# Eight matmuls of 64 rows by 32 columns in place of two of 64 by 128 in the maxima of an attention stage

## The chip, the cores and the metric

The kernel runs on one core of a Trainium2 chip. The metric is the device time of one execution in microseconds (us). Each kernel is run several times and the median counts; one execution of each is taken by the hardware profiler, and its trace is what is read here. The engines are named as in the profile: PE (TensorE matmuls), PEld (TensorE weight loads), DVE (VectorE), ACT (ScalarE), POOL (GpSimd), SP (SyncE, which issues DMAs).

## The reference

A tower of one layer on 8 sequences of 1024 tokens of width 128: an embedding with a softmax over 64 clusters, an attention of 8 heads of width 16, and a routed feed-forward layer of 64 experts, top 2, with a capacity of 128. The change is in the attention:

```
q = _ln(silu(xn) @ w_q + b_q) * 128 ** -0.5        # normed, with gain and shift
k = _ln(silu(xn) @ w_k + b_k)
v = silu(xn) @ w_v + b_v
w = softmax(einsum('bhid,bhjd->bhij', qh, kh), axis=-1)
o = einsum('bhij,bhjd->bhid', w, vh)
out = silu(o) @ w_o + b_o
```

## The kernel before

Three stages run one after the other: `embed` writes q and k as sums of bf16 parts and v as fp32 rows to memory, `attend` does the attention, and `finish` does the output projection and the feed-forward layer. The diff touches `attend` alone.

`attend` goes through the 8 batches in four pairs. A pair has 64 steps (`PAIR`); a step is one tile of 128 keys against 512 queries (one of two halves) for the four heads of one group. Each of q and k is stacked in parts on the rows of one tile, so that one matmul gives a score at nearly fp32 precision: `qs` and `ks` have 99 rows, 96 of products and 3 for the negative maximum of each query, so that the exponential needs no other subtraction. Those maxima must be known earlier. They come from a coarser product with four of the six terms, 64 rows. `qd` and `kd` hold a second copy of these rows on partitions 64 to 127, so that the two halves of the keys can go through the upper and lower rows of the array.

A **unit of maxima** is 128 queries of one head against all 1024 keys: a matmul on rows 0 to 63 (L993) writes 512 scores into the first bank of a `psM` buffer, and one on rows 64 to 127 (L995) writes the other 512 into the second bank and counts up `max_scored`. VectorE reduces both banks to the negative maximum (L1089) and counts up `max_free`; there are two `psM` buffers (`MRING`). When the 16 maxima of a set are done, POOL splits them into bf16 parts (L891 to L897), VectorE transposes them (L1080), and SP places them in the rows of `qs` (L917), some 13 steps before they are needed (`LEAD`).

**Scores** (L1012) are four matmuls for each head, one for each strip of 32 keys, so that each writes 32 partitions of one of three `psS` buffers (`SRING`). ScalarE takes the exponential of each (L1064) and counts up `score_free`. **Values** (L1026) are added for four heads, each in a strip of 17 columns at partition 32 times the head, in fp32, which takes two passes: eight matmuls.

Each engine works through its own list, in the order in which the Python loops write it. TensorE's order in a step is written in `pair`: scores of heads 0 and 1, a unit of maxima that is 13 steps ahead, scores of heads 2 and 3, another unit, and the values of the step before. Ahead of the first step stand 26 units alone, and the last 13 steps have no units. Semaphore waits stand ahead of each unit (`max_free`), of the scores of each head (`score_free`: the exponential three heads earlier) and of the values.

Three lines of `embed` are used for comparison: the matmuls of L700 (128 rows, 128 columns), L669 (64 rows, 128 columns) and L657 (128 rows, 64 columns) with L715 (128 rows, 128 columns), all in fp32.

Of the kernel before, what the change touches and what calls it, by code (L numbers as in the profile page):

```python
# [25 lines left out]
P = 128  # L26
# [19 lines left out]
BANK = 512  # L46
# [7 lines left out]
PEAK_ROWS = HD * PEAK_TERMS  # L54
# [7 lines left out]
HP = 32  # L62
# [738 lines left out]
def attend(nc, qk_parts, v_rows, o_cols, inv_l, h_rows, stacks, maxima, stores, inputs):  # L801
# [7 lines left out]
    SRING, MRING, PRING = 3, 2, 4  # L809
    HTILES = TOKT // HALVES  # L810
# [6 lines left out]
    with ctx:  # L817
# [3 lines left out]
        def ps(name, shape):  # L821
            return ctx.enter_context(nc.psum_tensor(name, shape, F32))

        def sem(name):
            return ctx.enter_context(nc.semaphore("b_" + name))
# [4 lines left out]
        qs, ks, qd, kd = ([i[name] for i in into] for name in ("qs", "ks", "qd", "kd"))  # L830
# [7 lines left out]
        psM = [ps(f"psM{i}", [P, HALVES, BANK]) for i in range(MRING)]  # L838
# [9 lines left out]
        max_scored = sem("max_scored")  # L848
# [10 lines left out]
        with nc.Block() as block:  # L859
            @block.sync  # L860
            def _(sp):
                preset(sp, score_free, 1)
                preset(sp, prob_free, PRING)
                preset(sp, max_free, MRING)
                preset(sp, max_t_done, 2)
                preset(sp, out_free, 1)
                for i in range(2):
                    preset(sp, o_stored[i], 16)
# [9 lines left out]
        def place(step):  # L878

            g = step // STEPS  # L880
            return g, (g // GROUPS) % 2, g % GROUPS, step % STEPS // TOKT, step % TOKT

        with nc.Block() as block:
# [95 lines left out]
            @block.tensor  # L979
            def _(pe):  # L980
                def find_max(p, step):

                    g, buf, gb, half, _ = place(step)
                    if step % STEPS == 0:

                        pe.wait_ge(loaded[buf][gb], (p + 1 + step // PAIR) * 16 * GROUP_LOADS)
                    for m in range(M_STEP):
                        unit = step % TOKT * M_STEP + m
                        hh = GH * gb + unit // HTILES
                        at = half * BANK + unit % HTILES * P  # L990
                        count = step * M_STEP + m
                        pe.wait_ge(max_free, p * PAIR * M_STEP + count + 1)
                        nc.tensor.matmul(psM[count % MRING][:, 0, :], qs[buf][0:PEAK_ROWS, half, hh, unit % HTILES * P:(unit % HTILES + 1) * P],  # L993
                                         ks[buf][0:PEAK_ROWS, hh, 0:BANK], start=True, stop=True)
                        nc.tensor.matmul(psM[count % MRING][:, 1, :], qd[buf][PEAK_ROWS:P, hh, at:at + P],  # L995
                                         kd[buf][PEAK_ROWS:P, hh, :], start=True, stop=True).then_inc(max_scored, 1)
                        yield

                def score(p, step, heads):
                    g, buf, gb, half, tile = place(step)  # L1000
                    if step % TOKT == 0 and heads[0] == 0:
                        e = step // TOKT

                        if e % (SETS // 2) == 0:
                            pe.wait_ge(cleared[buf], 1)
                        pe.wait_ge(max_loaded[e % 2], (p * (SETS // 2) + e // 2 + 1) * 16 * PLACES)
                    for hh in heads:
                        unit = step * GH + hh

                        pe.wait_ge(score_free, p * PAIR * GH + 1 + max(unit - SRING + 1, 0))  # L1010
                        for q in range(P // HP):
                            last = nc.tensor.matmul(psS[unit % SRING][q * HP:(q + 1) * HP, :],  # L1012
                                                    ks[buf][0:ROWS, GH * gb + hh, tile * P + q * HP:tile * P + (q + 1) * HP],
                                                    qs[buf][0:ROWS, half, GH * gb + hh, :], start=True, stop=True)
                        last.then_inc(scored, 1)

                def add_values(p, step):
                    g, buf, gb, _, tile = place(step)

                    if step % (PAIR // 2) == 0:  # L1020
                        pe.wait_ge(v_loaded[buf], (p + 1) * 16)
                    pe.wait_ge(score_free, p * PAIR * GH + (step + 1) * GH + 1)
                    if tile == 0:
                        pe.wait_ge(out_free, p * (PAIR // TOKT) + step // TOKT + 1)
                    for hh in range(GH):
                        last_mm = nc.tensor.matmul(psO[HP * hh:HP * hh + VW, :], vs[buf][:, tile, GH * gb + hh, :],  # L1026
                                                   prob[step % PRING][:, hh, :], start=tile == 0, stop=tile == TOKT - 1)
                    last_mm.then_inc(prob_free, 1)

                def pair(p, last):  # L1030
                    for step in range(PAIR):
                        ahead = step + LEAD
                        units = find_max(p, ahead) if not (last and ahead >= PAIR) else iter(())
                        score(p, step, (0, 1))
                        next(units, None)
                        score(p, step, (2, 3))
                        next(units, None)
                        if step:
                            add_values(p, step - 1)
                    add_values(p, PAIR - 1)  # L1040

                pe.wait_ge(out_cleared, 1)
                for step in range(LEAD):
                    for _ in find_max(0, step):
                        pass
                for p in range(PAIRS):
                    pair(p, p == PAIRS - 1)
# [551 lines left out]
```

## Time and profile before

| | |
|---|---|
| median of 3 runs | 1218.09 us (1213.06 to 1218.91) |
| profiled execution | 1214.78 us, its span 1213.0 us |
| TensorE's mean granted clock | 0.915 |
| busy: PE, DVE, ACT, POOL | 1021.1 us (84%), 984.6 us (81%), 761.1 us (63%), 222.4 us (18%) |

Times in rows are from the start of the span. A row of the timeline merges like instructions that follow each other: start, length, engine, line, operation, output and inputs, rows by columns of the array, shapes, count; in brackets the engine's idle time before and what ended it. "issue" is idle time in which the engine waited for nothing that the profile shows. Matmuls are pipelined and their ends are modelled, so their starts are read rather than their lengths.

### The profile page before, as it was taken

To read this page: it belongs to the slowest core of one execution; us is meant where nothing else is said; L and a number is where in the kernel's file an instruction comes from. 1 tells how busy PE (TensorE), PEld (TensorE's weight loads), DVE (VectorE), ACT (ScalarE), POOL (GpSimd) and SP (SyncE) were. 2 spreads that over 40 slices of the span, in tenths; PEclk is the share of its full clock that TensorE was granted. 3 is DMA by queue.
4 is the path that set the end of the run, shared out by engine and by line. 5 is a ranking of instruction groups with operands and counts; after the bars stand their busy time and mean duration, and the time that the engine had idled before them with its cause. 6 is when DMAs were issued, how large, how long until landed. Compare 5 with 4: busy or idle time off the path is not lost. (4 is left out here: it accounts for less than half of the span.)

```text
span 1213.0 us, 24549 instructions
## 1 busy us (share of the span) xinstructions
PE 1021.1 (84%) x9072; PEld 448.6 (37%) x9072; DVE 984.6 (81%) x2004; ACT 761.1 (63%) x1414; POOL 222.4 (18%) x321
## 2 busy tenths in 40 slices
PE   0585673727999999999999999999999858898878
PEld 0564563601222222222222222222222225857566
DVE  4579798868888888888888888888898338879794
ACT  0357565723777777777777777777777844251432
POOL 6776857330000000000000000000000002202020
PEclk9976676756999999999999999999999987989899
DMA  3232947893473553644636546454400231313011
GB/s 70 68 103 88 206 122 89 162 221 38 61 104 51 77 88 53 86 76 68 97 50 85 80 68 79 68 85 62 75 19 18 65 122 55 105 52 98 23 35 36
DMA packets 92058, 97.25 MB, mean 80 GB/s; under 512 B 26289, under 2 KB 64758, under 8 KB 91958
## 3 DMA queue, kind: packets, MB, share of 16 engines
q1 hardware_dynamic: 80950, 86.46, 38.7%
q0 software_dynamic: 2560, 5.25, 3.3%
q10 hardware_dynamic: 8448, 4.20, 1.1%
q8 instruction: 64, 1.05, 0.4%
q14 instruction: 36, 0.29, 0.1%
HBM read 61.36 MB, written 34.08 MB: 79 GB/s over the span
## 5 line engine op out<-in xcount | busy, mean ns | idle before, releaser
L1089 DVE TENSOR_REDUCE b_neg_max<-psM 128x1 f32<-128x1024 f32 x512 | 603.1, 1219 | 83.6 <-PE psM L995 83.6
L1064 ACT ACTIVATE prob<-psS 128x512 f32<-128x512 f32 x1024 | 528.5, 605 | 173.4 <-PE psS L1012 173.4
L1012 PE MATMUL psS<-qs,ks 99*32 99x512 bf16 x4096 | 337.7, 386 | 11.0 <-ACT prob L1064 4.9
L1026 PE MATMUL psO<-prob,vs 128*17 128x512 f32 x2048 | 268.6, 598 | 0.2 <-ACT prob L1064 0.2
L993 PE MATMUL psM<-ks,qs 64*128 64x512 bf16 x512 | 204.3, 399 | 29.8 <-PEq L859 15.0
L1012 PEld LDWEIGHTS psS<-qs,ks 99*32 99x32 bf16 x4096 | 111.2, 95 | 282.2 <-ACT prob L1064 211.2
L995 PE MATMUL psM<-kd,qd 64*128 64x512 bf16 x512 | 204.3, 399 | 0.0
L891 POOL CAST mpart<-b_neg_max 128x16 bf16<-128x16 f32 x32 | 6.3, 196 | 650.5 <-DVE b_neg_max L1089 642.4
L993 PEld LDWEIGHTS psM<-ks,qs 64*128 64x128 bf16 x512 | 47.5, 93 | 202.9 <-issue 145.3
L326 POOL DMA_INDIRECT emb<-in_table,idx x80 | 80.4, 1005 | 34.0 <-issue 18.0
L1285 ACT ACTIVATE y_t<-c_psT 128x512 f32<-128x512 f32 x16 | 9.6, 597 | 87.6 <-PE c_psT L1345 87.6
L1377 PEld LDWEIGHTS c_psT<-w_sb,hid 128*128 128x128 f32 x512 | 59.7, 192 | 0.5
L1377 PE MATMUL c_psT<-w_sb,hid 128*128 128x128 f32 x512 | 59.7, 275 | 0.0
L1026 PEld LDWEIGHTS psO<-prob,vs 128*17 128x17 f32 x2048 | 35.3, 95 | 58.7 <-ACT prob L1064 55.5
L679 PE MATMUL a_psA<-ident,inv_in 128*128 128x128 f32 x64 | 15.6, 426 | 45.8 <-DVE inv_in L447 42.5
L1259 POOL TENSOR_TENSOR c_rstd<-c_var_eps,neg_half 128x4 f32<-128x4 f32 x16 | 16.3, 1053 | 182.9 <-DVE c_var_eps L1444 182.9
L1367 PE MATMUL c_psF<-y_t,w_sb 128*128 128x512 f32 x64 | 40.0, 711 | 11.0 <-ACT hid L1297 11.0
L995 PEld LDWEIGHTS psM<-kd,qd 64*128 64x128 bf16 x512 | 47.5, 93 | 0.0
L657 PE MATMUL a_psA<-ident,expo 128*64 128x128 f32 x64 | 10.8, 326 | 37.3 <-ACT expo L560 32.5
L439 DVE TENSOR_SCALAR o_in<-h,a_mv,a_rs 128x128 f32<-128x128 f32 x64 | 36.6, 648 | 1.1 <-POOL a_rs L343 1.0
L595 ACT ACTIVATE qk<-qk,k_offset,a_rs 128x128 f32<-128x128 f32 x64 | 25.7, 481 | 18.3 <-DVE k_offset L472 18.3
L1410 DVE SCALAR_TENSOR_TENSOR half_o<-o_in,inv_in 128x512 f32<-128x512 f32 x16 | 10.0, 682 | 32.7 <-PEq L1210 32.7
(132 smaller groups left out, 1134.3 us busy)
## 6 DMA issues: line engine op xcount, KB each, us to landing
qk_parts<-qk_part SPq DMA_DIRECT2D x48, 256.0 KB, 4.0
qs<-qk_parts SPq DMA_DIRECT2D x192, 64.0 KB, 4.4
ks<-qk_parts SPq DMA_DIRECT2D x96, 128.0 KB, 5.1
qd<-qk_parts SPq DMA_DIRECT2D x64, 128.0 KB, 4.6
o_cols<-ot SPq DMA_DIRECT2D x32, 256.0 KB, 6.5
qs<-mpart_t SPq DMA_DIRECT2D x384, 1.0 KB, 1.7
v_rows<-vrow SPq DMA_DIRECT2D x16, 272.0 KB, 11.7
vs<-v_rows SPq DMA_DIRECT2D x8, 544.0 KB, 7.0
```

The source lines that it names most:

```text
L326: nc.gpsimd.indirect_dma_start(out=emb[w][:, t, :], out_offset=None, in_=table, in_offset=bass.IndirectOffsetOnAxis(ap=idx[w][:, t:t + 1], ...
L439: last = nc.vector.tensor_scalar(xn[w][:, t, :], h[w][:, t, :], mv[w][:, t, 0:1], rs[w][:, t:t + 1], ALU.subtract, ALU.mult)
L595: last = nc.scalar.activation(qk[w][:, t, 1, :], qk[w][:, t, 1, :], ACT.Identity, bias=k_offset[w][:, t:t + 1], scale=rs3[w][:, 2 * t + 1: ...
L993: nc.tensor.matmul(psM[count % MRING][:, 0, :], qs[buf][0:PEAK_ROWS, half, hh, unit % HTILES * P:(unit % HTILES + 1) * P], ks[buf][0:PEAK_ ...
L995: nc.tensor.matmul(psM[count % MRING][:, 1, :], qd[buf][PEAK_ROWS:P, hh, at:at + P], kd[buf][PEAK_ROWS:P, hh, :], start=True, stop=True).t ...
L1012: last = nc.tensor.matmul(psS[unit % SRING][q * HP:(q + 1) * HP, :], ks[buf][0:ROWS, GH * gb + hh, tile * P + q * HP:tile * P + (q + 1) * HP],
L1026: last_mm = nc.tensor.matmul(psO[HP * hh:HP * hh + VW, :], vs[buf][:, tile, GH * gb + hh, :], prob[step % PRING][:, hh, :], start=tile == ...
L1064: nc.scalar.activation(prob[step % PRING][:, hh, :], psS[unit % SRING][:, :], ACT.Exp).then_inc(score_free, 1)
L1089: nc.vector.tensor_reduce(neg_max[e % 2][:, unit:unit + 1], psM[count % MRING][:, :, :], AX.XY, ALU.max, negate=True).then_inc(max_free, 1)
L1259: nc.gpsimd.tensor_tensor(rstd[w][:, :], var_eps[w][:, :], c["neg_half"][:, 0:TILES], ALU.pow).then_inc(rstd_done, 1)
L1367: nc.tensor.matmul(dst, c["w1"][:, k * P:(k + 1) * P], y_t[w][:, :], start=True, stop=True).then_inc(up_done, 1)
L1377: last = nc.tensor.matmul(psT[w][:, 1, t * DIM:(t + 1) * DIM], hid[w][:, k, t * P:(t + 1) * P], c["w2"][:, k, :], start=False, stop=t == T ...
```

## The change

A unit of maxima keeps its two halves of the rows, its buffer, its waits and its one count at the end. The 128 queries, which were the 128 columns of one weight load, are divided into four strips of 32; each strip has its own load and its own matmul in each half of the rows, and writes its 32 partitions of the same two banks. Two matmuls and two loads become eight and eight.

```
-                        nc.tensor.matmul(psM[count % MRING][:, 0, :], qs[buf][0:PEAK_ROWS, half, hh, unit % HTILES * P:(unit % HTILES + 1) * P],
-                                         ks[buf][0:PEAK_ROWS, hh, 0:BANK], start=True, stop=True)
-                        nc.tensor.matmul(psM[count % MRING][:, 1, :], qd[buf][PEAK_ROWS:P, hh, at:at + P],
-                                         kd[buf][PEAK_ROWS:P, hh, :], start=True, stop=True).then_inc(max_scored, 1)
+                        for q in range(P // HP):
+                            strip = slice(q * HP, (q + 1) * HP)
+                            nc.tensor.matmul(psM[count % MRING][strip, 0, :],
+                                             qs[buf][0:PEAK_ROWS, half, hh, unit % HTILES * P + q * HP:unit % HTILES * P + (q + 1) * HP],
+                                             ks[buf][0:PEAK_ROWS, hh, 0:BANK], start=True, stop=True)
+                            last = nc.tensor.matmul(psM[count % MRING][strip, 1, :],
+                                                    qd[buf][PEAK_ROWS:P, hh, at + q * HP:at + (q + 1) * HP],
+                                                    kd[buf][PEAK_ROWS:P, hh, :], start=True, stop=True)
+                        last.then_inc(max_scored, 1)
```

## Rows read from the trace of the kernel before

**Rows 1.** The page: busy us of each engine, share of the span, instructions.

```profile
PE 1021.1 (84%) x9072; PEld 448.6 (37%) x9072; DVE 984.6 (81%) x2004; ACT 761.1 (63%) x1414; POOL 222.4 (18%) x321
```

**Rows 2.** Steps with units: us, busy PE, PEld, DVE, ACT, POOL, granted clock, DMA.

```profile
288.00:952.40 664.40, 657.20 (x6812) 184.93 (x6812) 581.55 (x518) 517.15 (x1004) 25.20 (x122) 1.00 0.46 67
```

**Rows 3.** Timeline of PE, one step and the start of the next.

```profile
602.69 0.62 PE L1012 MATMUL psS<-qs,ks 99*32 99x512 bf16 x8
603.24 0.39 PE L993 MATMUL psM<-ks,qs 64*128 64x512 bf16 x1
603.25 0.39 PE L995 MATMUL psM<-kd,qd 64*128 64x512 bf16 x1
603.56 0.69 PE L1012 MATMUL psS<-qs,ks 99*32 99x512 bf16 x8
...
604.18 0.39 PE L995 MATMUL psM<-kd,qd 64*128 64x512 bf16 x1
604.50 1.05 PE L1026 MATMUL psO<-prob,vs 128*17 128x512 f32 x8
605.37 0.62 PE L1012 MATMUL psS<-qs,ks 99*32 99x512 bf16 x8
```

**Rows 4.** Timeline of DVE in the same step.

```profile
603.67 2.35 DVE L1089 TENSOR_REDUCE b_neg_max<-psM 128x1 f32<-128x1024 f32 x2 [0.32 <-PE psM L995]
```

**Rows 5.** Timeline of ACT in the same step: head 0 alone, then all four.

```profile
603.20 0.60 ACT L1064 ACTIVATE prob<-psS 128x512 f32<-128x512 f32 x1 [0.61 <-PE psS L1012]
603.20 2.06 ACT L1064 ACTIVATE prob<-psS 128x512 f32<-128x512 f32 x4 [0.61 <-PE psS L1012]
```

**Rows 6.** Timeline of PEld in the same step: the load of head 3.

```profile
603.85 0.10 PEld L1012 LDWEIGHTS psS<-qs,ks 99*32 99x32 bf16 x4 [0.18 <-ACT prob L1064]
```

**Rows 7.** Timeline of PE where the steps have no units.

```profile
952.39 0.40 PE L1012 MATMUL psS<-qs,ks 99*32 99x512 bf16 x4 [0.32 <-ACT prob L1064]
952.61 1.03 PE L1026 MATMUL psO<-prob,vs 128*17 128x512 f32 x8
...
954.62 0.40 PE L1012 MATMUL psS<-qs,ks 99*32 99x512 bf16 x4 [0.33 <-ACT prob L1064]
```

**Rows 8.** Waits of PEld before units, 350 to 850: total us, times, longest.

```profile
PEld psM L993 <- issue: 109.2, 344, 0.4
...
PEld psM L993 <- DVE b_neg_max L1089: 10.2, 24, 0.4
```

**Rows 9.** Timeline of PE in the embedding, three narrow windows.

```profile
117.71 0.50 PE L700 MATMUL a_psV<-w_qkv,h_in 128*128 128x128 f32 x3
118.05 0.27 PE L657 MATMUL a_psA<-ident,expo 128*64 128x128 f32 x1
...
126.83 0.50 PE L700 MATMUL a_psV<-w_qkv,h_in 128*128 128x128 f32 x3
127.26 0.32 PE L669 MATMUL a_psV<-coarse_w_sb,expo_t 64*128 64x64 f32 x1
...
229.91 0.50 PE L700 MATMUL a_psV<-w_qkv,h_in 128*128 128x128 f32 x3
230.25 0.27 PE L715 MATMUL a_psQK<-ident,qk 128*128 128x128 f32 x1
```

**Rows 10.** Busy time at the last two of these places, columns as in rows 2.

```profile
126.80:127.30 0.50, 0.50 (x6) 0.38 (x5) 0.08 (x1) 0.50 (x1) 0.49 (x2) 1.00 1.14 146
229.90:230.30 0.40, 0.40 (x6) 0.40 (x5) 0.37 (x6) 0.40 (x1) 0.00 (x0) 1.00 1.10 138
```

**Rows 11.** PE timelines in windows that end at 603.563, 603.573 and 604.520.

```profile
603.56 0.39 PE L1012 MATMUL psS<-qs,ks 99*32 99x512 bf16 x1
...
603.56 0.40 PE L1012 MATMUL psS<-qs,ks 99*32 99x512 bf16 x4
...
604.50 0.62 PE L1026 MATMUL psO<-prob,vs 128*17 128x512 f32 x4
```

**Rows 12.** The page's DMA queues: packets, MB, share of 16 engines' span.

```profile
q8 instruction: 64, 1.05, 0.4%
```

## The prediction

> **What bounds the kernel now.** I read the page first: TensorE is busy 84% of the span, VectorE 81%, ScalarE 63% [rows 1]. The attention stage is the only one that the diff touches, so the next view is a table by stretch: the steps with units of maxima take 664 of the 1213 us, TensorE is busy in 657 of them, and its clock is granted in full [rows 2]. A busy TensorE is not yet TensorE at its peak, so I went on to one step in order of time. The step that begins at 602.69 ends at 605.37, 2.68 us later [rows 3]: scores of two heads, a unit of maxima (L993 beside L995), scores of two heads, a unit, then the values, after which the next scores start. The waits count 368 units in 500 us, two to a step, so 2.72 us is the mean and this step an ordinary one [rows 8].
>
> VectorE and ScalarE have room in that step. Two reductions take 2.35 us together, and before them VectorE had waited 0.32 us for the unit [rows 4]. ScalarE's four exponentials take 2.06 us, and before them it had waited 0.61 us for scores [rows 5]. So the order on TensorE sets the step, with one exception: the second half of the second pair of scores (head 3) waits for ScalarE. It loads at 603.85, after 0.18 us of waiting for an exponential [rows 6], that of head 0, which ran from 603.20 for 0.60 us [rows 5]. A group of four score strips is followed by the next group of its kind after 0.22 us where nothing is waited for (952.39, 952.61) [rows 7]. Head 2 began at 603.56 [rows 3], so head 3 could have begun at 603.78. It lost 0.07 us to ScalarE: a slack in the middle of the step, in which something may get longer for nothing.
>
> **Where TensorE loses time.** 512 columns stream in 0.22 us, yet a unit of maxima holds the array for 0.31 to 0.32 us until the next group starts (603.25 to 603.56, 604.18 to 604.50), and the scores before a unit hold it as long [rows 3]. So each of the four changes between units and the rest costs about 0.10 us beyond streaming. They are no semaphore waits: 344 of the 368 unit loads ended an idle time put down to "issue", with 0.32 us in the mean, and 24 followed VectorE [rows 8]. Scores and values, both in strips of up to 32 columns over 99 or 128 rows, follow each other without this loss: the values 0.22 us after a score group [rows 7], the next scores 0.87 us after the values began, which is four times 512 columns (604.50, 605.37) [rows 3].
>
> **What the change could remove.** A unit now differs from its neighbours in two ways: 64 rows against 99 or 128, and one strip of 128 columns against strips of 32. The change removes the second difference and keeps the first. Which of them costs the 0.10 us decides the sign. The embedding stage has each difference alone. Rows only: L700 has 128x128 and L669 has 64x128. Three L700 begin at 126.83, and L669 follows 0.43 us after the first of them, where L715 (128x128) follows another three after 0.34 us. A change of rows alone costs 0.09 us, at a granted clock of 1.00 in both places [rows 9, 10]. Columns only: L700 (128 columns) to L657 (64 columns) takes 0.34 us after three, so nothing [rows 9]. The rows account for all of the loss that a unit shows today and the columns for none. I therefore keep all four losses. What remains open is that 64 columns from column 0 may not be a strip to the chip at all, so the column change may be untested.
>
> The Trainium skill, TensorEngine Tiling (Array Packing), Key Properties, says that changing the tiling mode, not just the tile, drains TensorE, and the page lists 64x32 and 128x32 as different configurations. By that rule, which speaks against this change, all four losses stay; the L669 rows agree with it, and the L657 rows (128 to 64 columns at no loss) do not, or are no change of mode.
>
> **What it adds.** Per unit, eight matmuls and eight weight loads instead of two and two. Their columns stream at once if the strips run side by side, as the four strips of a score group do. What is added is the time until the last one has started. After such a loss, the four strips of a score group appear as one in a view that ends at 603.563 and as four in one that ends at 603.573 [rows 11]: they start about 0.0033 us apart (0.01 over three steps). Eight starts spread over 7 x 0.0033 = 0.023 us, two over 0.003: +0.020 us for a unit. Upper end: of the value matmuls, the nearest other group, four have started by 604.520 after 604.50, so they stand at most some 0.0065 apart [rows 11]: 7 x 0.0065 - 0.003 = +0.042 us. Lower end: 0, if the next group's first strip could be loaded as soon as its own strip is done. I take +0.020, because scores have the same type and the same strips. TensorE's rate of instructions is no bound: 36 pairs of load and matmul are needed in 2.68 us, one in 0.074, and the strips above start far closer than that. The Trainium skill, TensorE: Matmul & The Clock Gate, Measured speedup vs the span model, has about 4 ns for each further tile; by that figure a unit would grow by 24 ns and the estimate for the kernel would be 5.8 us.
>
> **The sum.** Steps with units: 512 units less 26 before the first scores, two to a step, 243. The first unit of a step pushes head 2 by 0.020, which falls into the 0.07 that head 3 waits anyway: nothing. The second unit pushes the values and the next step: +0.020. 243 x 0.020 = +4.9 us; with 0.042, +10 us. If ScalarE's wait were not there, the first unit would double that. The 26 early units pace with VectorE, and nothing waits for their 0.020. Semaphores: still one increment a unit, on the last matmul. VectorE gets each unit 0.020 later and has 0.32 us to spare; POOL, SP and the DMAs are not touched. The profiled execution had 1214.8 us (span 1213.0 and 1.8 around it), so 1219.7 by its own time; the median of the runs is 1218.1, 3.3 above, so I forecast 1223, with its own range 1218 to 1228.
>
> **The rivals.**
> (1) Faster: the loss came with the columns. The units then follow as values follow scores. Head 3 still starts 1.16 us into the step, held by ScalarE (in the steps without units, of 2.23 us from 952.39 to 954.62, it waits for ScalarE too [rows 7]). After it come 0.22 to the unit, 0.24 to the values and 0.87 to the next step: 2.49 us instead of 2.68. That is the second unit's two losses; the first unit's turn into a longer wait for ScalarE. 243 x 0.19 = 46 us: 1172. For it: strips of equal width are the rule among groups that follow without loss. Against: the rows-only change at 0.09. Chance 0.15.
> (2) Much slower: the strips do not run side by side. If only the upper and lower rows come one after the other: +0.22 a unit, so 0.44 - 0.07 = 0.37 a step, +90 us, 1308. If the four strips come in rounds: three more of 0.22 a unit, 1.32 - 0.07 = 1.25 a step, +304 us, 1522. Against: L993 and L995 start within 0.01 [rows 3] and four score strips too [rows 11]. Chance 0.03 for the halves and 0.02 for the rounds, 0.05 together. The Trainium skill, TensorE: Matmul & The Clock Gate, The mechanism, says that a weight load overlaps matmuls in flight only where the row group differs; by that rule the strips would come in rounds. The score strips, which share their rows and still start within 0.01, speak against it.
> (3) Slower by more than the spread: 6144 further instructions must be supplied, a third more on top of TensorE's 18,144 loads and matmuls (9072 each) [rows 1]. An instruction queue moved 64 packets in 0.4% of 16 engines' span [rows 12], 1.2 us each; some 22 more packets, each exposed whole, would be +26 us, 1244. Against: no such stall is seen in the stage now. Chance 0.14, with spreads beyond 0.042 in it.
> (4) No change: the next group starts strip by strip, and the spread is hidden: 1218. Chance 0.05.
> The forecast has the remaining 0.61.
>
> **How the numbers follow.** The range 1206 to 1245 holds the forecast, (3), (4) and the scatter of the runs below the median; it leaves out (1) at 0.15 and (2) at 0.05. About 0.5%, 6 us, is what a measurement of this kernel can tell from no change. The forecast is 0.4%, so near that bound that I split it: 0.39 within, 0.22 above. Faster 0.15; within 0.39 + 0.05 = 0.44; slower 0.22 + 0.14 + 0.05 = 0.41.
>
> **What would show it.** Right: steps of 2.70 us; still 0.31 us between a unit's last start and the next group's load; the eight matmuls of a unit starting within 0.03 us; head 3's wait for ScalarE shorter by 0.02. Wrong: units that load 0.22 us after the scores before them (rival 1), a unit's rows with starts 0.2 us apart (rival 2), idle time of TensorE put down to issue where no unit stands (rival 3). The weakest step is that a loss seen with fp32 matmuls in another stage is taken for the one here.

## The result, and the profile after

The median of 15 runs is 1219.82 us, against 1214.80 for the kernel before, run beside it as often. The ratio is 1.0044 [1.0029, 1.0059]: slower by 0.3 to 0.6%, where the forecast was +0.4%. The profiled execution took 1218.22 us, 3.4 more than the one before.

The page of the changed kernel: busy times, the instruction queue, and the loads of the units' upper halves (columns as in [rows 1] and [rows 12]; for the loads, busy us and mean ns, then the idle time before them).

```profile
PE 1023.1 (84%) x12144; PEld 454.0 (37%) x12144; DVE 984.7 (81%) x2004; ACT 761.5 (63%) x1414; POOL 220.7 (18%) x321
...
q8 instruction: 88, 1.44, 0.6%
...
L995 PEld LDWEIGHTS psM<-ks,qs 64*32 64x32 bf16 x2048 | 56.0, 89 | 204.2 <-issue 144.6
```

TensorE has 3072 more matmuls and as many more loads, and 24 more instruction packets (64 in [rows 12]). The waits of PEld from 350 to 850 us, beside [rows 8]:

```profile
PEld psM L995 <- issue: 108.7, 341, 0.4
...
PEld psM L995 <- DVE b_neg_max L1094: 10.5, 26, 0.4
```

Nearly every unit still begins after idle time that no semaphore explains, 0.32 us in the mean, as before. One step of the changed kernel on PE, beside [rows 3]; L995 and L998 are the upper and the lower half, L1017 the scores, L1031 the values:

```profile
603.87 0.62 PE L1017 MATMUL psS<-qs,ks 99*32 99x512 bf16 x8
604.42 0.39 PE L995 MATMUL psM<-ks,qs 64*32 64x512 bf16 x1
...
604.44 0.39 PE L998 MATMUL psM<-kd,qd 64*32 64x512 bf16 x1
604.76 0.67 PE L1017 MATMUL psS<-qs,ks 99*32 99x512 bf16 x8
605.36 0.39 PE L995 MATMUL psM<-ks,qs 64*32 64x512 bf16 x1
...
605.38 0.39 PE L998 MATMUL psM<-kd,qd 64*32 64x512 bf16 x1
605.70 1.05 PE L1031 MATMUL psO<-prob,vs 128*17 128x512 f32 x8
606.57 0.40 PE L1017 MATMUL psS<-qs,ks 99*32 99x512 bf16 x4
```

A unit's eight matmuls start within 0.02 us. From the last of them to the next group are 0.32 us, as in [rows 3]: the loss stands. From the first of them it is 0.34 where it was 0.32. Head 3 starts 1.16 us into the step, as before, with a shorter wait (0.18 in [rows 6]):

```profile
605.03 0.10 PEld L1017 LDWEIGHTS psS<-qs,ks 99*32 99x32 bf16 x4 [0.16 <-ACT prob L1069]
```

So the first unit's 0.02 us are taken out of that wait, and the second unit's lengthen the step. The starts of two steps, seven ordinary steps apart, before and after:

```profile
600.02 0.62 PE L1012 MATMUL psS<-qs,ks 99*32 99x512 bf16 x8
...
618.75 0.39 PE L1012 MATMUL psS<-qs,ks 99*32 99x512 bf16 x2
```

```profile
644.87 0.40 PE L1017 MATMUL psS<-qs,ks 99*32 99x512 bf16 x4
...
663.72 0.40 PE L1017 MATMUL psS<-qs,ks 99*32 99x512 bf16 x4
```

18.85 us for seven is 2.693 a step; before it was 18.73 for seven, 2.675 in the mean of such steps. About every eighth step is longer in both kernels, and it grew too: 2.91 us from 618.75 to 621.66 before, 2.93 from 620.03 to 622.96 after. These starts, those of the stage, and head 3 of the first step that has no units (952.39 before [rows 7]), before and after:

```profile
288.07 0.62 PE L1012 MATMUL psS<-qs,ks 99*32 99x512 bf16 x4 [1.37 <-issue]
...
621.66 0.39 PE L1012 MATMUL psS<-qs,ks 99*32 99x512 bf16 x2
```

```profile
288.10 0.62 PE L1017 MATMUL psS<-qs,ks 99*32 99x512 bf16 x4 [1.35 <-issue]
...
620.03 0.38 PE L1017 MATMUL psS<-qs,ks 99*32 99x512 bf16 x1
...
622.96 0.39 PE L1017 MATMUL psS<-qs,ks 99*32 99x512 bf16 x2
...
955.89 0.40 PE L1017 MATMUL psS<-qs,ks 99*32 99x512 bf16 x4 [0.32 <-ACT prob L1069]
```

From 288.07 to 952.39 before and from 288.10 to 955.89 after, the stage grew by 3.5 us. The profiled executions differ by 3.4, so all of it is there. Cut where scores follow values, the part with units has 239 stretches in either trace (nearly all of them single steps). Taken in order, 232 of them grew, by 0.0176 us in the mean and 4.1 us together. Of the other seven, six have a wait for the maxima that lengthens the step in one of the two traces only; together the seven are 0.6 us shorter. That makes the 3.5.

### The profile page after: what moved, and what is told of

It reads as the page before. It is cut to its first block and busy times, and to the rows that moved or that the text cites. A ratio compares the mean times of both kernels' runs of the same rounds, so it can differ in the third digit from the quotient of the medians.

```text
span 1216.4 us, 30693 instructions
## 1 busy us (share of the span) xinstructions
PE 1023.1 (84%) x12144; PEld 454.0 (37%) x12144; DVE 984.7 (81%) x2004; ACT 761.5 (63%) x1414; POOL 220.7 (18%) x321
## 5 line engine op out<-in xcount | busy, mean ns | idle before, releaser
L1017 PE MATMUL psS<-qs,ks 99*32 99x512 bf16 x4096 | 333.9, 386 | 9.7 <-ACT prob L1069 4.5
L1031 PE MATMUL psO<-prob,vs 128*17 128x512 f32 x2048 | 268.8, 598 | 0.2 <-ACT prob L1069 0.2
L995 PE MATMUL psM<-ks,qs 64*32 64x512 bf16 x2048 | 214.6, 399 | 30.9 <-PEq L859 16.6
L1017 PEld LDWEIGHTS psS<-qs,ks 99*32 99x32 bf16 x4096 | 111.0, 95 | 277.6 <-ACT prob L1069 205.2
L998 PE MATMUL psM<-kd,qd 64*32 64x512 bf16 x2048 | 214.6, 399 | 0.0
L995 PEld LDWEIGHTS psM<-ks,qs 64*32 64x32 bf16 x2048 | 56.0, 89 | 204.2 <-issue 144.6
L1031 PEld LDWEIGHTS psO<-prob,vs 128*17 128x17 f32 x2048 | 35.3, 95 | 58.9 <-ACT prob L1069 55.7
L998 PEld LDWEIGHTS psM<-kd,qd 64*32 64x32 bf16 x2048 | 56.0, 89 | 0.0
L657 PE MATMUL a_psA<-ident,expo 128*64 128x128 f32 x64 | 9.6, 302 | 35.6 <-ACT expo L560 31.9
L715 PE MATMUL a_psQK<-ident,qk 128*128 128x128 f32 x128 | 27.6, 395 | 13.2 <-ACT qk_full L604 11.6
```

Source lines behind the costliest of these rows:

```text
L715: last = nc.tensor.transpose(psQK[w][:, a, t * P:(t + 1) * P], qk[w][:, t, a, :], c["ident"][:, :])
L995: nc.tensor.matmul(psM[count % MRING][strip, 0, :], qs[buf][0:PEAK_ROWS, half, hh, unit % HTILES * P + q * HP:unit % HTILES * P + (q + 1) ...
L998: last = nc.tensor.matmul(psM[count % MRING][strip, 1, :], qd[buf][PEAK_ROWS:P, hh, at + q * HP:at + (q + 1) * HP], kd[buf][PEAK_ROWS:P, h ...
```

## The experiments

The open question was the weakest step: rows alone lose, columns alone do not, or so the embedding seemed to say. Three theories were tried. *Rows*: only the change from 64 to 99 or 128 rows loses. *Any difference*: rows or columns alone lose as much. *Fixed cost*: the 0.02 us are not a spread of starts but a price of strips as such.

**Columns alone.** The unit on 96 rows, the six terms of the scores, so that no rows change. `qd` and `kd` are loaded and not read.

```
-  psM[..][:, 0, :]  <- qs[0:PEAK_ROWS, .. 128 queries], ks[0:PEAK_ROWS, hh, 0:BANK]
-  psM[..][:, 1, :]  <- qd[PEAK_ROWS:P, .. 128 queries], kd[PEAK_ROWS:P, hh, :]
+  for bank in range(HALVES):
+      psM[..][:, bank, :] <- qs[0:DATA_ROWS, .. 128 queries], ks[0:DATA_ROWS, hh, bank * BANK:(bank + 1) * BANK]
```

> Each unit of maxima is two matmuls of 96 rows by 128 columns, one after the other, on the six terms that the scores use (qs and ks; the four terms in qd and kd are loaded but not read). Against its neighbours only the width differs. Theory (rows): the loss of 0.10 us at each change comes with the change from 64 rows to 99 or 128, so here there is none. A unit then streams 2 x 0.216 = 0.43 us instead of 0.22 plus two losses; head 2 starts 0.87 us into the step as before, head 3 at 1.16, the values at 1.80, step 2.67 us, the time of the kernel before within 0.3%. Rival (any difference of shape loses): each of the four changes still costs 0.10 on top of 0.43 us of streaming, step about 2.98 us, 243 x 0.31 = +75 us, some 1290 us.

1299.9 us, ratio 1.0695 [1.0674, 1.0716]. The rival's 1290 was nearly met (its step was to be 2.98 us; it is 3.04), and the theory of rows fell. PE:

```profile
601.06 0.62 PE L1013 MATMUL psS<-qs,ks 99*32 99x512 bf16 x8
601.61 0.61 PE L994 MATMUL psM<-ks,qs 96*128 96x512 bf16 x2
602.14 0.61 PE L1013 MATMUL psS<-qs,ks 99*32 99x512 bf16 x8
602.69 0.60 PE L994 MATMUL psM<-ks,qs 96*128 96x512 bf16 x2
603.23 1.05 PE L1027 MATMUL psO<-prob,vs 128*17 128x512 f32 x8
```

Two matmuls that stream 0.22 each take 0.53 and 0.54 us until the next group: 0.10 is lost, by the width alone.

**Neither.** The same 96 rows, and four strips of 32 columns for each bank, so a unit of the shape of the scores.

```
+  for bank in range(HALVES):
+      for q in range(P // HP):
+          psM[..][q * HP:(q + 1) * HP, bank, :] <- qs[0:DATA_ROWS, .. 32 queries], ks[0:DATA_ROWS, hh, bank ..]
```

> As the run with 96 rows by 128 columns, but in four strips of 32 columns, eight matmuls for a unit; nothing in its shape differs from the scores, apart from 96 rows for 99. Theory (rows) and the rival (any difference) expect the same: no loss at any change, step 2.67 us, the time of the kernel before within 0.3%. If the losses stay here, they belong to neither rows nor columns but to something else about a unit, such as its banks, and the step would be about 2.98 us, some 1290 us.

1216.05 us, ratio 1.0005 [0.9988, 1.0022], as expected, so the losses do not belong to something else about a unit, such as its banks. PE:

```profile
601.36 0.61 PE L1014 MATMUL psS<-qs,ks 99*32 99x512 bf16 x8
601.79 0.61 PE L995 MATMUL psM<-ks,qs 96*32 96x512 bf16 x8
602.22 0.68 PE L1014 MATMUL psS<-qs,ks 99*32 99x512 bf16 x8
602.74 0.61 PE L995 MATMUL psM<-ks,qs 96*32 96x512 bf16 x8
603.17 1.03 PE L1028 MATMUL psO<-prob,vs 128*17 128x512 f32 x8
```

A group follows after 0.43 us, twice 0.215, with no loss (0.52 after the scores of heads 2 and 3, as head 3 waits for ScalarE). TensorE streams 0.43 us more per step than with row halves side by side, and saves the losses; the two come out even. With these two runs all four combinations are measured: both differences (before), rows alone (the changed kernel) and columns alone lose 0.10 us at each change, and only equal shapes lose nothing. Equal is meant of the tile: groups of 96, 99 and 128 rows, and of 17 and 32 columns, follow each other without loss.

**What L657 is.** Why did its 64 columns lose nothing in [rows 9]? Here a unit's first bank has one matmul of 128 columns and its second two strips of 64.

```
+  for bank, width in enumerate((P, P // 2)):
+      for q in range(P // width):
+          psM[..][q * width:(q + 1) * width, bank, :] <- qs[0:DATA_ROWS, .. width queries], ks[0:DATA_ROWS, hh, bank ..]
```

> Units of 96 rows; the first 512 keys with one matmul of 128 columns, the other 512 with two strips of 64 columns. Between the two, inside the unit, nothing is waited for. If 64 columns from column 0 are another shape to the chip than 128 columns, the 64-column matmuls start 0.31 us after the 128-column one, with a loss of 0.10; if they are not (as L657 in the embedding seemed to say), 0.22 us after it. Time some 1300 us (0.22), or some 1350 us (0.31: 486 units at 0.09 to 0.10 more).

1354.7 us in one run, and the 64-column matmuls start 0.32 us after the 128-column one, inside a unit (602.35 to 602.67):

```profile
602.35 0.39 PE L995 MATMUL psM<-ks,qs 96*128 96x512 bf16 x1
...
602.67 0.41 PE L995 MATMUL psM<-ks,qs 96*64 96x512 bf16 x2
```

So 64 columns are another shape for a bf16 matmul. L657 is an fp32 transpose in the kernel's code (so is L715), and it had none of this loss; I had taken it for a strip. The Trainium skill, TensorEngine Tiling (Array Packing), Gotcha 2: Feature Incompatibilities, says that column tiling excludes transpose mode with fp32 input, which fits a transpose that runs untiled; no run here shows whether that is the reason.

**Which unit pays.** Four strips in one unit of each step only.

```
+  width = HP if m == 0 else P      # first unit only; m == 1 in the second run
+  for q in range(P // width): ...
```

> Only the first unit of each step (and of each early pair) is divided into four strips; the second is as in the kernel before. Theory: the first unit's 0.018 us fall into the time that head 3 waits for ScalarE; step 2.675 us, the time of the kernel before within 0.1%. Rival (a spread costs wherever it stands): half of the measured slowdown or more, +0.2 to +0.4%, step 2.69 us.

> Only the second unit of each step is divided into four strips. Theory: this unit carries the whole cost, step 2.693 us, +3.5 to +5 us, +0.3 to +0.4%. Rival (a spread costs wherever it stands): half of the slowdown, +0.2%, step 2.684 us.

First only: ratio 1.0013 [1.0000, 1.0027], and seven steps take 18.72 us, 2.675 each, the length of the kernel before. Second only: 1.0040 [1.0027, 1.0053], and 18.86 us for seven, 2.693 each, the length of the changed kernel. The second unit carries the step, and the first unit's 0.02 us cost none. Rows of PE, the starts of the two steps in either run:

```profile
644.17 0.40 PE L1018 MATMUL psS<-qs,ks 99*32 99x512 bf16 x4
...
662.89 0.39 PE L1018 MATMUL psS<-qs,ks 99*32 99x512 bf16 x2
```

```profile
648.67 0.40 PE L1018 MATMUL psS<-qs,ks 99*32 99x512 bf16 x4
...
667.53 0.39 PE L1018 MATMUL psS<-qs,ks 99*32 99x512 bf16 x3
```

**Two strips of 64.** The same loop with `P // 2` for `HP`: four matmuls for a unit.

> Units of maxima in two strips of 64 columns instead of four of 32, 64 rows as before: four matmuls for a unit. Theory (the cost is the spread of starts, 0.0033 us for each further matmul, of the second unit alone): +0.007 us a step, 2.68 us, +1.6 us or +0.1%. Rival (a strip costs something by itself, such as its load at a width below 128): as much as with four strips, 2.693 us, +0.3 to +0.4%.

Here the theory of the spread missed: 18.85 us for seven steps (644.87 to 663.72, the same two rows as in the changed kernel), 2.693 each, and a ratio of 1.0056 [1.0038, 1.0074], no less than with four strips. Either strips have a fixed price, or a wider strip costs something that its smaller spread saves. To tell these apart, three runs kept only the upper half of each unit from the first step on (the maxima over the second 512 keys are left out), with one matmul of 128, two of 64 or four of 32 columns:

```
+  for q in range(P // width):          # width 128, 64, 32
+      psM[..][q * width:(q + 1) * width, 0, :] <- qs[0:PEAK_ROWS, .. width queries], ks[0:PEAK_ROWS, hh, 0:BANK]
```

> From the first step on, a unit is only its upper half: one matmul of 64 rows by 128 columns; the maxima over the second 512 keys are left out. The base for the two runs below: the next group starts some 0.317 us after the unit's matmul. Time within 0.5% of the kernel before.

> Only the upper half of a unit, in two strips of 64 columns, two matmuls; the maxima over the second 512 keys are left out. From the unit's first start to the next group, beside the base of one matmul of 128 columns: +0.003 us if only the spread of starts costs; +0.02 us if any strip narrower than 128 columns costs a fixed amount, however many there are; +0.017 us if the spread and the time to load a strip of its width (64 columns in 0.027 at 2.4 GHz, where 128 columns load as fast as 32) add up.

> Only the upper half of a unit, in four strips of 32 columns, four matmuls; the maxima over the second 512 keys are left out. From the unit's first start to the next group, beside the base of one matmul of 128 columns: +0.010 us if only the spread of starts costs; +0.02 us if any strip narrower than 128 columns costs a fixed amount; +0.010 us if spread and load add up, so less than with two strips of 64 columns.

The times, 1219.8, 1218.4 and 1218.6 us in one run each, are too close to tell. The steps do it; the starts of the same two steps, for 128, 64 and 32 columns:

```profile
645.55 0.40 PE L1019 MATMUL psS<-qs,ks 99*32 99x512 bf16 x4
...
664.26 0.40 PE L1019 MATMUL psS<-qs,ks 99*32 99x512 bf16 x4
```

```profile
646.08 0.40 PE L1019 MATMUL psS<-qs,ks 99*32 99x512 bf16 x4
...
664.88 0.39 PE L1019 MATMUL psS<-qs,ks 99*32 99x512 bf16 x3
```

```profile
644.15 0.40 PE L1019 MATMUL psS<-qs,ks 99*32 99x512 bf16 x4
...
662.91 0.40 PE L1019 MATMUL psS<-qs,ks 99*32 99x512 bf16 x4
```

18.71, 18.80 and 18.76 us for seven steps: 2.673, 2.686 and 2.680. Two strips of 64 cost more than four of 32, which neither a fixed price (equal) nor the spread alone (less) gives. From a unit's first start to the values, the medians over some 240 second units in each trace are 0.316, 0.333 and 0.326 us: +0.017 and +0.010, the two figures expected from spread and load together. From the last start they are 0.316, 0.330 and 0.316. So four strips of 32 cost their spread alone, and strips of 64 another 0.014. Why is argued and not shown. The loads of the three runs, 350 to 850 us, mean ns after the busy time:

```profile
L1000 PEld LDWEIGHTS psM<-ks,qs 64*128 64x128 bf16 x369 | 34.1, 92 | 119.9 <-issue 109.2 <-DVE b_neg_max L1096 10.6
```

```profile
L1000 PEld LDWEIGHTS psM<-ks,qs 64*64 64x64 bf16 x734 | 39.0, 103 | 119.0 <-issue 108.1 <-DVE b_neg_max L1096 10.9
```

```profile
L1000 PEld LDWEIGHTS psM<-ks,qs 64*32 64x32 bf16 x1472 | 36.4, 89 | 119.4 <-issue 109.4 <-DVE b_neg_max L1096 10.0
```

A load of 64 columns is the longest, by 0.011 us over one of 128 and by 0.014 over one of 32. That fits, but the ends of matmuls are modelled and those of loads may be, so it is a hint. The Trainium skill, TensorE: Matmul & The Clock Gate, Weight-path perf modes, has a fast load for a full weight of 128 columns that is not fp32, measured at about twice the speed. A strip of 64 does not get it; by that figure, an estimate, it would load in the time of the 128 columns. The loads here do not agree: the 64 columns take longer, 103 ns for 92.

**Fewer changes.** If each change of shape costs 0.10 us, the order can avoid two of four. Both units stand between heads 2 and 3, where TensorE waits for ScalarE.

```
-  score(p, step, (0, 1)); next(units, None); score(p, step, (2, 3)); next(units, None)
+  score(p, step, (0, 1, 2)); next(units, None); next(units, None); score(p, step, (3,))
```

> The units as in the kernel before, 64 rows by 128 columns, but both stand together between the scores of heads 2 and 3, so that a step has two changes of shape instead of four. Theory (a loss for each change): without other waits the step would be 0.44 + 0.32 (loss before the first unit) + 0.22 + 0.315 (loss after the second) + 0.22 + 0.87 = 2.38 us; the second unit then waits for VectorE, whose two reductions start 1.14 us apart and leave a buffer free 1.27 us after they start, which brings the step to 2.50 us: -0.17 x 243 = -42 us, some 1174 us, -3.5%. Rival (a loss for each unit, wherever it stands): the second unit follows the first by 0.31 us instead of 0.22, and the step is 2.50 us by VectorE or more, so the time tells little and the trace decides; rival (ScalarE or VectorE takes up what TensorE gives back): the time stays within 1% of the kernel before.

> The paired order with the units in four strips of 32 columns as in the changed kernel. Theory: two changes a step as with the paired order of 128 columns, and the spread of starts on top, +0.02 us a step: about 5 us above that run, some 1179 us, -3.1% against the kernel before. Rival (equal width helps once the changes are fewer): at or below the paired order with 128 columns.

1184.8 us, ratio 0.9737 [0.9712, 0.9761], and with strips of 32 columns 1193.4 us, 0.9815 [0.9797, 0.9833]. Both are faster than the kernel before, and both gain less than expected (29 to 35 us where 42 were forecast, 20 to 25 where some 37 were). The first on PE:

```profile
601.73 0.82 PE L1012 MATMUL psS<-qs,ks 99*32 99x512 bf16 x12
602.49 0.39 PE L993 MATMUL psM<-ks,qs 64*128 64x512 bf16 x1
...
602.71 0.38 PE L993 MATMUL psM<-ks,qs 64*128 64x512 bf16 x1
...
604.11 0.82 PE L1012 MATMUL psS<-qs,ks 99*32 99x512 bf16 x12
604.86 0.39 PE L993 MATMUL psM<-ks,qs 64*128 64x512 bf16 x1
...
605.33 0.39 PE L993 MATMUL psM<-ks,qs 64*128 64x512 bf16 x1
...
606.74 0.82 PE L1012 MATMUL psS<-qs,ks 99*32 99x512 bf16 x12
```

Where VectorE has left a buffer free, the second unit follows the first after 0.22 us (602.49 to 602.71), so the rival (a loss for each unit, wherever it stands) is out: a unit behind its like loses nothing. Steps alternate between some 2.38 and 2.63 us, as the second unit waits for VectorE in every other one: 2.50 in the mean, as worked out. What is missing goes with a wait that was small before; the waits of the first scores of a set for their maxima, before and in the paired order:

```profile
PEld psS L1012 <- DMA qs<-mpart_t: 8.4, 15, 1.6
```

```profile
PEld psS L1012 <- DMA qs<-mpart_t: 27.6, 23, 3.3
...
PE psS L1012 <- DMA qs<-mpart_t: 7.1, 12, 2.3
```

Steps are shorter, so 13 steps ahead are less time. With strips the same order is slower by 8.7 us, where 5 were expected, so equal width does not help there either; why it is more than 5 was not pursued. The last run sets `LEAD = TOKT + 7`, 15 steps.

> The paired order with units of 128 columns, and the units 15 steps ahead instead of 13. In the paired run the first scores of a set waited 35 us in all for the maxima to land, 10 us in the kernel before. Theory: with 15 steps most of these 35 us go, and two more early steps cost 2 x 2.27 us at VectorE's pace: some 15 us below the paired run, 1170 us, -3.7% against the kernel before. Rival (the maxima were late because VectorE was, not for want of a lead): within 5 us of the paired run.

1170.9 us, ratio 0.9630 [0.9604, 0.9656], as expected: the best of this study, 44 us below the kernel before and 14 below the paired order. No wait for the maxima is left among the stage's waits, and the gain, 42 to 48 us by its interval, is no longer short of the 42 that the paired order was to give.

## Why the prediction was right, and where it was not

- **The losses stay** was right: 0.32 us from a unit's last start to the next group, in both kernels.
- **"The rows account for all of the loss that a unit shows today and the columns for none"** was half wrong. The rows do account for all. But the columns alone lose as much, since the loss is one for each change of shape, whatever differs. The L657 rows, on which the second half rested, are those of a transpose. The four losses were kept for a reason that was half wrong, and the forecast survived by luck: making one of two differences equal removes nothing. The rule of the Trainium skill, TensorEngine Tiling (Array Packing), Key Properties, on changes of tiling mode, which the prediction set against the L657 rows, agrees with what every run here shows of the attention stage (0.10 us at each change of tile, none without); the L657 rows stay open.
- **+0.020 us for a unit**, from starts 0.0033 apart, was right: 0.34 for 0.32 us from the first start. The step grew by 0.018, as a divided unit starts some 0.002 sooner after its scores (median 0.329 us after their first start, 0.331 before). That the spread is the whole price holds for strips of 32 columns; I would have forecast 64 wrongly by it.
- **The slack before head 3** hides the first unit's share: shown by the two runs with one divided unit.
- **The sum** was +4.9 us. The 232 stretches that grew show +4.1, at 0.0176 each for 0.020; the stage as a whole shows +3.5, as the waits for the maxima, which the sum left out, fell otherwise in the profiled execution. The runs show 3.5 to 7.2 (0.0029 and 0.0059 of 1214.8). That their medians differ by 5.0, so close to 4.9, is partly luck.
- **"36 pairs of load and matmul"** was miscounted: a step has 16 for the scores, 16 for the units and 8 for the values, 40 in all, one in 0.067 us. The conclusion stands, since the eight of a unit start 0.0033 apart.
- **Rival (1)** did not come, and neither did **(2)**: the eight start within 0.02. **(3)**: 24 more packets, and no idle time put down to issue grew (108.7 us before units, 109.2 in [rows 8]). **(4)** did not come either: the spread shows.
- The forecast of 1223 was laid on a median of three runs; over 15 the kernel before has 1214.8, and its profiled execution, 1219.7 with the sum, was the better base.

## What to carry to other kernels

Among the bf16 matmuls of this stage and its fp32 values, a group follows another without loss only if rows and columns of the tile are both equal; matching one of the two bought nothing and cost the spread of more starts. Count the changes of shape in a loop, 0.10 us each here, before changing the shapes: putting like groups side by side made the kernel 2.6% faster, and 3.7% with the longer lead that it then wanted, where dividing them made it 0.4% slower. And a comparison taken from another stage should be of the same kind of instruction; the transpose that lost nothing was not.

## What the runs showed of the hardware that was not expected

A unit of twice the streaming (96 rows, one half after the other, 0.43 us) costs the same as two row halves side by side with a loss on each side (0.22 + 0.20). Two strips of 64 columns cost more than four of 32 (0.333 against 0.326 us from the first start), and one of 128 least (0.316).
